# Reordering the first fifth of a fused attention and node-graph kernel, and the way its reused weights are cast

### Which function is being tuned?

```python
# layer 0: causal attention with latent K and V (2 kv groups of 32), 8 query heads
q = (x @ wq); k_lat = x @ wk_down; v_lat = x @ wv_down
k = k_lat @ wk_up; v = v_lat @ wv_up
y = causal_softmax(q k^T * scale) v
x1 = layernorm(x + y @ wo)
# layer 1: six nodes; nodes[-1] = x1
for c in range(6):                      # nsrc = min(c + 1, 5)
    q = ew[c, 0] * (nodes[in_q] @ We[eq] + be[eq])
    k = ew[c, 1] * (nodes[in_k] @ We[ek] + be[ek])
    v = ew[c, 2] * (nodes[in_v] @ We[ev] + be[ev])
    o = mha(q, k, v, Wq[c], Wk[c], Wv[c], Wo[c])   # 8 heads of 128, not causal
    nodes[c] = act_w[c] * o + q
out = layernorm(x1 + layernorm(nodes[5]) * ln_g + ln_b)
```

### What does the change do?

Up to node 0 the order of the events is another: block 0's K and V projections come before the folded query weight, the fused-weight products are spread otherwise over the causal blocks and node 0 (five of nine pairs come after the causal blocks' order ends), and the fill events stand between the scores and the values of a step instead of behind the values. Block norms alternate between two float32 buffers (`ctxf` and `lnx`), x1 is cast by VectorE into `PX` and stored from there, and node 0's first edge projection of block 3 reads `PX`. Node 0 goes pass by pass over all four blocks with one weight each, and the query projections of its blocks 2 and 3 move into slot 0. The eleven small constant loads become three. A reused weight is loaded once with the cast on the way, stored from SBUF as bf16 (`stw`) and read from there for the later three blocks; the DRAM-to-DRAM casts are gone.

```diff
@@ -45,6 +45,20 @@
 
 
 
+def spread(steps, fill):
+
+    total = sum(cost for _, cost in fill)
+    out, done, at = [], 0.0, 0
+    for k, (before, behind) in enumerate(steps):
+        out += before
+        while at < len(fill) and done + fill[at][1] / 2 <= total * (k + 1) / len(steps):
+            out.append(fill[at][0])
+            done += fill[at][1]
+            at += 1
+        out += behind
+    return out + [e for e, _ in fill[at:]]
+
+
 def interleave(steps, fill):
 
     total = sum(cost for _, cost in fill)
@@ -79,12 +93,13 @@
 
 
 def x_projections(qb):
-    return ([(("ql", qb, g), 8) for g in range(2)] + [(("kl", qb, g), 8) for g in range(2)] + [(("vl", qb), 10)]
-            + [(("cn", qb, w), 1) for w in range(4)] + neg_chain(qb, 1))
+    return ([(("kl", qb, g), 8) for g in range(2)] + [(("vl", qb), 10)] + ([(("wql", kc), 2) for kc in range(CH)] if qb == 0 else [])
+            + [(("ql", qb, g), 8) for g in range(2)] + [(("cn", qb, w), 1) for w in (2, 3, 0, 1)] + neg_chain(qb, 1))
 
 
 def after_causal(qb):
-    return ([(("cwo", qb, m), 2) for m in range(CH)] + [(("dn", qb, m), 2) for m in range(CH)] + norm_chain(qb) + [(("x1o", qb), 0)])
+    return ([(("cwo", qb, m), 2) for m in range(CH)] + [(("dn", qb, m), 2) for m in range(CH)] + norm_chain(qb)
+            + [(("px", qb, m), 1) for m in range(CH)] + [(("x1o", qb), 0)])
 
 
 def prep(f):
@@ -96,18 +111,22 @@
     return out + [(("pb", f), 20)]
 
 
+PREPS = [prep(f) for f in range(9)]
+GAP = [(("gap",), 8)]
+
+
 def causal_steps(qb):
 
     units = [(qb, g, kt) for g in range(2) for kt in range(4 * qb + 4)]
     steps = []
     for k, unit in enumerate(units):
-        step = [("cs",) + units[0]] if k == 0 else []
+        before = [("cs",) + units[0]] if k == 0 else []
         if k + 1 < len(units):
-            step.append(("cs",) + units[k + 1])
-        step.append(("cp",) + unit)
+            before.append(("cs",) + units[k + 1])
+        behind = [("cp",) + unit]
         if unit[2] == 4 * qb + 3:
-            step.append(("cf", qb, unit[1]))
-        steps.append(step)
+            behind.append(("cf", qb, unit[1]))
+        steps.append((before, behind))
     return steps
 
...
@@ -119,19 +138,17 @@
 
 
 def first_node():
-    out = []
-    for hp in range(2):
-        blks = (2 * hp, 2 * hp + 1)
-        for b in blks:
-            out += [(("e0", b, m), 8) for m in range(CH)] + [(("qst", 0, b), 0)]
-        for b in blks:
-            out += heads_pass("kh", 0, b, []) + [(("stk", 0, b), 0)]
-        for b in blks:
-            out += [(("vh", 0, b, t, ns), 8) for t in range(4) for ns in range(2)] + [(("stv", 0, b), 0)]
-        for b in blks:
-            out += heads_pass("qh", 0, b, [])
-        out += [(("cvt", 2 * hp), 0), (("cvt", 2 * hp + 1), 0)]
-    return out + [(("km", 0), 1)] + neg_chain(4, 4)
+
+    e0 = [[(("e0", b, m), 8) for m in range(CH)] + [(("qst", 0, b), 0)] for b in range(4)]
+    kh = [heads_pass("kh", 0, b, []) + [(("stk", 0, b), 0)] for b in range(4)]
+    vh = [[(("vh", 0, b, t, ns), 8) for t in range(4) for ns in range(2)] + [(("stv", 0, b), 0)] for b in range(4)]
+    norm = after_causal(3)
+    cut = norm.index((("st2", 3), 8)) + 1
+    out = weave(norm[:cut], e0[0] + e0[1]) + weave(e0[2] + PREPS[4], norm[cut:]) + e0[3] + kh[0] + kh[1]
+    out += PREPS[5] + kh[2] + kh[3] + vh[0] + PREPS[6] + vh[1] + vh[2] + vh[3] + PREPS[7]
+    last = PREPS[8]
+    qh = [heads_pass("qh", 0, b, []) for b in range(2)]
+    return out + qh[0] + [(("km", 0), 1)] + weave(qh[1], neg_chain(4, 1)) + last
 
 
...
@@ -164,11 +180,11 @@
     kh = kh[:-1]
     vh = [(("vh", n, qb, t, ns), 8) for t in range(4) for ns in range(2)] if n >= 2 else []
     stk, stv = [(("stk", n, qb), 0)], [(("stv", n, qb), 0)] if n >= 2 else []
-    cvt = []
-    if qb and 3 * c + qb + 3 < len(CONVERTED):
-        cvt = [(("cvt", 3 * c + qb + 3), 0)]
     ready = [(("km", n), 1)] + neg_chain(4 + 4 * n, 2) if qb == 3 else []
     late = neg_chain(4 + 4 * c + 2, 2) if qb == 0 and c >= 1 else []
+    if s == 0:
+        first = [e for b in range(2, 4) for e in heads_pass("qh", 0, b, [])]
+        return first + kh[:2] + neg_chain(5, 3) + kh[2:] + kn1 + stk
     if not before:
         return late + kh + vh[:1] + kn1 + stk + vh[1:] + stv
     tot, rec, hl, bc = finish(s - 1)
@@ -177,10 +193,10 @@
     qe = [(("qe", q, pq, m), 8) for m in range(CH)] + [(("qst", q, pq), 0)]
     out += tot + kh[:1] + rec + kh[1:2] + hl + kh[2:3] + bc[:2] + kh[3:6]
     if n >= 2:
-        out += weave(bc[2:], kh[6:]) + kn1 + stk + cvt + wo + ready + vh[:3] + qe + vh[3:] + stv + heads_pass("qh", q, pq, []) + late
+        out += weave(bc[2:], kh[6:]) + kn1 + stk + wo + ready + vh[:3] + qe + vh[3:] + stv + heads_pass("qh", q, pq, []) + late
     else:
         vq = [(("vh", 1, pq, t, ns), 8) for t in range(4) for ns in range(2)] + [(("stv", 1, pq), 0)]
-        out += weave(bc[2:], kh[6:7]) + cvt + wo + kh[7:] + qe + kn1 + stk + ready + vq + heads_pass("qh", q, pq, [])
+        out += weave(bc[2:], kh[6:7]) + wo + kh[7:] + qe + kn1 + stk + ready + vq + heads_pass("qh", q, pq, [])
     return out
 
 
@@ -219,15 +235,14 @@
 
 
 def work_order():
-    seq = [("wql", kc) for kc in range(CH)] + [("wol", g, ns) for g in range(2) for ns in range(2)]
-    seq += [e for e, _ in x_projections(0)]
-    todo = list(range(9))
-    for qb, count in enumerate((1, 2, 3, 2)):
-        chain = (after_causal(qb - 1) if qb else []) + (x_projections(qb + 1) if qb < 3 else [])
-        preps = [e for f in todo[:count] for e in prep(f)]
-        todo = todo[count:]
-        seq += interleave(causal_steps(qb), weave(preps, chain))
-    seq += [e for e, _ in weave([e for f in todo for e in prep(f)], after_causal(3))]
+    seq = [e for e, _ in x_projections(0)]
+    wol = [(("wol", g, ns), 8) for g in range(2) for ns in range(2)]
+    fills = [x_projections(1),
+             weave(PREPS[0], x_projections(2)),
+             weave(wol + PREPS[1] + PREPS[2][:6], x_projections(3) + after_causal(0)),
+             weave(PREPS[2][6:] + PREPS[3][:8], after_causal(1) + after_causal(2)) + PREPS[3][8:]]
+    for qb in range(4):
+        seq += spread(causal_steps(qb), fills[qb])
     seq += [e for e, _ in first_node()]
     for s in range(24):
...
         return [("pb", e[1])]
     if kind == "e0":
-        return [("e0", e[1] // 2)]
+        return [("e0",)]
     if kind in ("qh", "kh", "vh") and e[1] == 0:
-        return [(kind, 0, e[2] // 2)]
+        return [(kind, 0)]
     if kind in ("qh", "kh", "vh", "wo", "qe"):
         return [(kind, e[1], e[2])]
     return []
 
 
+def kept_weight(key):
+
+    return key[:2] in CONVERTED_NO and key[2] == 0
+
+
 def by_pool(key):
 
-    return key[0] in ("wql", "wol", "pa", "pb", "e0") or (key[0] in ("qh", "kh", "vh") and key[1] == 0)
+    return key[0] in ("wql", "wol", "pa", "pb", "e0") or (key[0] in ("qh", "kh", "vh") and key[1] == 0) or kept_weight(key)
 
 
 def src_of(e):
 
     if e[0] == "e0":
-        return ("e0", e[1])
+        return ("e0", e[1]) if e[1] < 3 else None
     if e[0] == "kh" and NODES[e[1]][2] is not None or e[0] == "vh" and NODES[e[1]][4] is not None:
         return (e[0], e[1], e[2])
...
                 first.setdefault(key, pos)
                 last[key] = pos
-        self.weight = {}
-        holder, loads, turn = {}, {}, {4: 0, 3: 0}
+        self.weight, self.weight_free, self.weight_kept, holder, loads = {}, {}, {}, {}, {}
+        until = base.index(("vh", 0, 3, 3, 1))
         for key in sorted(first, key=lambda k: (first[k], k[0] == "pb")):
-            many = 4 if key[0] in ("wql", "wol", "pa", "pb") else 3
-            slot = turn[many] % many
-            turn[many] += 1
-            insert(last[holder[slot]] if slot in holder else None, ("ldw", key))
+            slots = range(4) if last[key] <= until else range(3)
+            slot = min(slots, key=lambda n: (last[holder[n]] if n in holder else -1, n))
+            free = last[holder[slot]] if slot in holder else None
+            at = free
+            if slot in holder:
+                at = max(free, base.index(("ql", 0, 1)))
+                if key[:2] in CONVERTED_NO and key[2]:
+                    at = max(at, first[key[:2] + (0,)])
+            insert(at, ("ldw", key))
+            self.weight_free[key] = base[free] if slot in holder else None
+            if slot in holder and kept_weight(holder[slot]):
+                self.weight_kept[key] = CONVERTED_NO[holder[slot][:2]]
+            if kept_weight(key):
+                insert(first[key], ("stw", key))
             sem = f"d_c{slot}" if by_pool(key) else f"d_w{slot}"
             loads[sem] = loads.get(sem, 0) + 1
             holder[slot] = key
             self.weight[key] = (slot, sem, loads[sem])
-        self.weight_free = {}
-        holder = {}
-        for key in sorted(first, key=lambda k: (first[k], k[0] == "pb")):
-            slot = self.weight[key][0]
```

(150 more changed lines are left out.)

50 lines of the change are left out of this document (18 added, 32 removed).

### Where does the old version spend its time?

The page is one execution under the profiler, slowest core; times in us unless marked ns, Lnnn a source line. Parts: engine busy times, 40 slices in busy tenths (PEclk is TensorE's granted clock), DMA queues, the critical chain, the costliest instruction groups (busy, mean ns, idle before and its releaser), DMA issues.

```text
span 4334.9 us, 64765 instructions; the slowest of 8 cores (4323.2 to 4334.9 us)
## 1 busy us (share of the span) xinstructions
PE 3833.9 (88%) x20457; PEld 1615.4 (37%) x20846; DVE 1805.6 (42%) x3170; ACT 1892.2 (44%) x1975; POOL 46.4 (1%) x60
## 2 busy tenths in 40 slices
PE   3888838888999899999999999999999999998883
PEld 1333313333444334444434443444444344443331
DVE  2444434533334433433443344334433444335666
ACT  0333500025544245454445444445544455456661
POOL 0000000000000000000000000000000000000000
PEclk9999969999999999999999999999999999999997
DMA  9678556875765457677457765576665655544331
GB/s 170 111 163 175 106 124 153 138 172 138 232 194 181 151 185 197 179 217 220 160 176 218 223 176 180 185 208 177 187 193 194 166 185 175 175 151 146 127 122 58
DMA packets 289865, 735.42 MB, mean 170 GB/s; under 512 B 12688, under 2 KB 62480, under 8 KB 273680
## 3 DMA queue, kind: packets, MB, share of 16 engines
q1 hardware_dynamic: 185872, 426.47, 30.4%
q0 software_dynamic: 48384, 103.44, 16.5%
q10 hardware_dynamic: 55296, 201.35, 13.8%
HBM read 702.52 MB, written 163.58 MB: 200 GB/s over the span
## 4 chain that ended last, share of the span: by engine, by line
PE 78%; DVE 8%; DMA 7%; issue 5%; ACT 1%; DVEq 0%; another core or an unknown queue 0%; SPq 0%; ACTq 0%; POOL 0%; POOLq 0%
PE psR L580 46%; PE psS L719 14%; PE psC L734 13%; PE psM L744 4%; DMA x1b<-ctxf 2%; DMA vh<-ST 1%; DVE ctxf L1002 1%; DMA SRC<-x1b 1%; DMA Wr<-attn_wqT 1%; PE psR L588 1%; DVE NB L901 1%; DMA kh<-ST 1%; ACT Pb L1078 1%; PE psS L641 1%; DVE QH L784 1%
## 5 line engine op out<-in xcount | busy, mean ns | idle before, releaser
L1078 ACT ACTIVATE Pb<-psS,negC 128x1024 bf16<-128x1024 f32 x1536 | 1659.0, 1113 | 1599.6 <-PE psS L719 1135.7
L719 PE MATMUL psS<-QH,KV 128*128 128x512 bf16 x3010 | 909.6, 382 | 39.4 <-ACT Pb L1078 28.1
L734 PE MATMUL psC<-Pb,KV 128*128 128x512 bf16 x3003 | 906.4, 382 | 21.1 <-DVE ctxf L978 15.6
L734 PEld LDWEIGHTS psC<-Pb,KV 128*128 128x128 bf16 x3072 | 300.0, 98 | 389.8 <-issue 38.5
L719 PEld LDWEIGHTS psS<-QH,KV 128*128 128x128 bf16 x3072 | 280.7, 98 | 433.3 <-issue 154.1
L580 PE MATMUL psR<-SRC,Wr 128*128 128x512 bf16 x1508 | 363.7, 385 | 52.8 <-DMA SRC<-x1b 39.5
L580 PE MATMUL psR<-ctxn,Wr 128*128 128x512 bf16 x1491 | 359.4, 382 | 8.8 <-DVE ctxn L1006 5.2
L580 PE MATMUL psR<-qE,Wr 128*128 128x512 bf16 x1496 | 355.7, 381 | 4.8 <-DVE QH L784 1.4
L580 PE MATMUL psR<-NB,Wr 128*128 128x512 bf16 x1489 | 351.7, 379 | 6.6 <-DVE NB L1019 1.3
L968 DVE CAST ST<-psR 128x512 bf16<-128x512 f32 x192 | 132.6, 692 | 421.1 <-PE psR L580 405.9
L1045 ACT ACTIVATE Pb<-psS,negC 128x512 bf16<-128x512 f32 (+3 forms) x320 | 172.8, 626 | 236.4 <-PE psS L641 236.4
(11 more groups left out here) (135 smaller groups left out, 2446.7 us busy)
## 6 DMA issues: line engine op xcount, KB each, us to landing
Wr<-cvt SPq DMA_DIRECT2D x68, 2048.0 KB, 13.0
KV<-kh ACTq DMA_DIRECT2D x192, 512.0 KB, 5.0
KV<-vh ACTq DMA_DIRECT2D x192, 512.0 KB, 5.6
Wr<-fus SPq DMA_DIRECT2D x36, 2048.0 KB, 11.5
kh<-ST SPq DMA_DIRECT2D x24, 1024.0 KB, 23.8
vh<-ST SPq DMA_DIRECT2D x24, 1024.0 KB, 16.9
qR<-qsp SPq DMA_DIRECT2D x24, 1024.0 KB, 16.9
qsp<-qE SPq DMA_DIRECT2D x22, 1024.0 KB, 14.4
```

The lines of the kernel that those rows point to most:

```text
L719: mm = te.matmul(out=psS[:, (i % 2) * 1024 + h * 512:(i % 2) * 1024 + h * 512 + 512], lhsT=Kr[U % 2][:, kt * 128:(kt + 1) * 128], rhs=qh4[ ...
L734: mm = te.matmul(out=psC, lhsT=Vr[U % 2][:, kt, :], rhs=Pf[:, i % NP, h * 512:(h + 1) * 512], start=(kt == 0), stop=(kt == 15))
L1078: ac.activation(out=Pf[:, i % NP, :], in_=psS[:, (i % 2) * 1024:(i % 2) * 1024 + 1024], func=AF.Exp, bias=negC[:, 4 + s, u:u + 1], scale=1 ...
```

### What were the times without the change?

| | before |
|---|---|
| time, median of 3 (us) | 4347.74 (4339.77 to 4932.1) |
| the profiled execution: time, span (us) | 4335.93, 4334.9 |
| spans of the 8 cores (us) | 4323.2 to 4334.9 |
| mean granted TensorE clock | 0.963 to 0.965 of full speed |
| TensorE busy | 3833.9 us, 88% |
| ScalarE, VectorE busy | 1892.2 us, 1805.6 us |
| TensorE busy from 0 to 108 us | 39.87 us |
| TensorE busy from 108 to 542 us, the rest of the causal blocks | 363.74 of 434 us |
| TensorE busy from 542 to 650 us, between them and node 0 | 38.06 us, granted clock 0.70 |
| granted clock from 560 to 580 and from 640 to 660 us | 0.50 |
| TensorE busy from 650 to 1084 us | 367.35 of 434 us |
| TensorE busy from 1084 to 3252 us | 2075.08 of 2168 us |

### What happened to the run time?

New time over old: 0.9762, so faster.

| | before | changed |
|---|---|---|
| time, median (us) | 4343.76 (4338.56 to 4932.1) | 4240.4 (4236.59 to 4593.23) |
| ratio, 95% interval | | 0.9762 (0.9743 to 0.9781) |
| the profiled execution's span, slowest core (us) | 4334.9 | 4238.0 |
| TensorE busy | 3833.9 us, 88% (20457 of 20846 matmuls recorded) | 3877.9 us, 92% (all 20848 recorded) |
| HBM read | 702.52 MB | 649.04 MB |

The kernel is 2.4% faster, about 100 us, where 145 us were forecast. In some executions the four cores of one die run at a lower clock; these are left out of every comparison here.

What follows compares the result with a forecast made beforehand. The prediction took TensorE, busy 88% of the span, to bound the kernel. Its terms summed as 75 + 10 + 28 + 22 + 10 = 145 us, giving 4203 us, between 4165 and 4255.

Steps and rivals of the forecast that it cites:

- Handover: From causal blocks to node 0: two norm buffers and projections of finished blocks cover the residual-add and x1-reload waits, minus 75 us.
- 10 us of clock: Matmuls behind the handover's idle time run at half clock; removing that idle time gives back an estimated 10 us.
- Mask waits: Causal blocks: fill events in front of the values shorten the 42.1 us of waits for the causal mask, minus 28 us.
- Start: Before the causal scores: with one x block ahead of the folded query weight, scores begin at about 50 us, minus 22 us.
- the 8 us deducted: First causal block: it loses its weight products as fill, some 8 us taken off the gain at the start.
- Node 0, pass by pass: Node 0 pass by pass, with query projections moved into slot 0, fills some holes between 840 and 940 us, minus 10 us.
- Casting loads: In the slots: sixteen casting loads take longer, but each is issued two weights ahead, so nothing was counted.
- The forecast's 33.3 us: In the slots: the time the prediction gave a casting load, against 13.0 us, sixteen times.
- The rival: Slots: each of sixteen casting loads arrives 20.3 us late, 325 us in all, ending at about 4528 us; slower by over 2%: 0.03.

### Why was the prediction right in direction and range, and its sum some 40 us too large?

The kernel took 4240.4 us; forecast were 4203 us with a range of 4165 to 4255 us. The main cause of the gain is that TensorE's idle time at the handover from the causal blocks to node 0 went away: with the handover put back in full (one shared norm buffer, x1 stored by the casting transfer, block 2's norm last in the causal fill, node 0 behind the last norm and reading x1 back) the kernel took 4301.3 us, 62 us more. A second cause is the way of the casts: with the DRAM-to-DRAM casts alone put back it took 4263.7 us, 25 us more. The main cause of the missing part is the causal mask: with the mask alone moved ahead in VectorE's order the kernel took 4179.8 us, 59 us less.

- **Handover, forecast 75 us and 10 us of clock.** Right in mechanism. Before the change TensorE waited 43.2 us for block 3's residual add and 32.2 us for the reload of x1; after it, 2.6 and 1.4 us. Put back, the two waits were 38.4 and 26.7 us on one core, 43.1 and 31.0 us on another, and the time grew by 62 us. The 10 us of clock were not measured by themselves; the granted clock from the handover to slot 0 was 0.87 before, 0.97 after and 0.91 with the handover put back. The forecast explained the first wait by x1's store and the next x load in one shared buffer. The load did wait for the stores, 16.2 us for the float32 one and 25.7 us more for the casting one. But sharing the buffer was not enough for a wait: block 3's norm in block 2's buffer, with the reload put back too, cost only 25 us and showed no wait for block 3's x. It came back when x1 was stored by the casting transfer again and block 2's norm stood last in the causal fill. The second float32 buffer was therefore not needed beside these two; whether it alone would have been enough was not run.
- **Mask waits, forecast 28 us.** This is the step that failed. The step said that fill events in front of the values cover the wait. The waits rose from 42.1 to 48.3 us. The fill is work of TensorE, but each fill group has an eviction on VectorE, and the mask stood behind it in VectorE's order. With the fill put behind the values again the waits were 41.8 us and the time 4230.4 us: the move gained nothing. With the mask in front of the evictions they were 2.9 us and the time 4179.8 us.
- **Start, forecast 22 us net.** The number was nearly right, the mechanism in half. The forecast had the scores come at about 50 us because the folded query weight lands earlier, with one block of x ahead of it. They came at 50.9 instead of 79.8 us, so 28.9 us. The query weight was waited for until 32.3 us instead of 46.5 us, which is 14.2 us. The other 14.7 us lie between the weight and the scores, and the forecast didn't name them: block 0's K and V projections had already run, and the output projection's weight was no longer waited for (8.2 us) and multiplied there. The first causal block then ran without a weight product: it took 43.0 us against 61.8 us with one of 29.5 us, so about 11 us more than that product's absence would leave. TensorE was busy 27.99 of those 43.0 us and its granted clock was 0.62, against 0.91 before. Net that is 18 us; the 8 us deducted were 11.
- **Thinner fill in blocks 1 to 3, not forecast.** The causal stretch handed on 118 us of products and shrank by 88.5 us. Of the 30 us that it lost, 11 are those of the first block; the other 19 are these three blocks', and they contain 4.5 of the mask's further 6 us. TensorE's idle time in it did not fall with the work (at most 74.8 us before, 76.9 us after), and its clock was 0.87 against 0.93. The products are worth their time in the next stretch, where they fill the handover, so this is a price of the gain. How much of it is the distribution and how much the mask was not taken apart; with the mask moved the clock was back at 0.93.
- **Node 0, pass by pass, forecast 10 us.** Not measured by itself. From 662 us to slot 0 TensorE stood idle at most 36.4 us before, and from 520 us to slot 0 26.0 us after, but 11.5 us of the former are the wait beside the casts that the next point tells of, and the order of node 0 was not put back alone. The two query passes in slot 0 gain some 9 us: the rest of the kernel took on 34 us of matmuls and grew by 24.5 us.
- **Casting loads, counted as nothing.** The loads themselves were nearly free, as forecast: they took 26.4 to 29.7 us for `Wo`, `We` and `Wq`, and TensorE waited for none of these in the slots. For the one of `Wv` (39.7 us) it waited 5.1 us. The forecast's 33.3 us was no load of the slots: it is that of six `Wk` loads of the first stage, and the weights are seventeen, not sixteen. What was missed is the other side, the casts that disappear. Put back, two of them in node 0 delayed a store of V by 23 us and TensorE by 16 us. The sign that was overlooked: in the kernel before TensorE waited 11.5 us in node 0 for evictions whose staging buffer was held by a K store, beside casts of 40 us from issue to landing, in a stretch (662 to 933.6 us) in which the DMA engines were busy 69% already.
- **The rival, 325 us from late casting loads,** did not happen: the 5.1 us for `Wv` are all there was of it.

So the terms read, from the lengths of the stretches: from the handover on 88 + 9 = 97 us came where 75 + 10 + 10 = 95 were forecast, with the casts' share in them; the start gave 18 us for 22; and causal blocks 1 to 3, from which 28 us were forecast, lost 19 us. That is 96 us in place of 145, and nearly all that is missing is missing there. That the sum of the other terms fits so well is in part luck: they contain the casts, which were counted as nothing and whose wait alone was 11.5 us before. The 62, 25 and 59 us of the runs were measured one at a time in the changed kernel and need not add up to the same.

### What carries over to other kernels?

Fill hides a wait only if no engine on the waiting chain has to finish the fill's own work first: look at each engine's own order, not at the one list. Put the small operation that releases the bottleneck ahead of the evictions of its filler. When a wait ends on a shared buffer, look at the whole chain that frees it (norm, store, load, and what stands last): shortening the chain can remove the wait without a second buffer. Bulk transfers that nothing waits for can still delay short stores on the path when both run in the same stage.

### What did the runs show that was not expected?

- Holes of 1 to 3 us in TensorE's work cost more than their length. Moving the mask took 45.4 us of waits away and 56.6 us of the stretch, while the granted clock rose from 0.87 to 0.93. The first causal block, with TensorE busy 65% of it, was granted 0.62 of 2.4 GHz on average.
- A 1 MB store of V took 8.2 us in the changed kernel, where the DMA engines stood idle for part of that time, and 31.6 us beside two casts of a float32 weight of 1024x1024 each (43.9 and 65.3 us to landing), a factor of nearly four.
